# Merging the two edge stages of the third graph layer, with gathered rows parked in DRAM

**Trace summary.** How to read it: one execution, slowest core, us unless ns; L and a number is a source line. 1 busy time by engine, 2 the same in 40 slices (tenths; PEclk the granted TensorE clock), 3 DMA queues, 4 the chain that set the end, 5 groups by cost and what they waited for, 6 DMA issues and landing times. The chain is left out here.

```text
span 6031.4 us, 61146 instructions
## 1 busy us (share of the span) xinstructions
PE 2438.7 (40%) x15195; PEld 2225.1 (37%) x15195; DVE 2034.0 (34%) x5316; ACT 815.0 (14%) x1866; POOL 3299.1 (55%) x3495
## 2 busy tenths in 40 slices
PE   3344444444333333333999733334334222222221
PEld 3233333333323333332999722323333222222220
DVE  3344444444212222223777612222222122222223
ACT  1012111111100000000222201111111101101102
POOL 1655555555466666662111266666665566666664
PEclk6555555555555555555555555555555556655655
DMA  3222222222112222221222212222222334344433
GB/s 81 61 57 61 61 59 61 59 61 61 42 46 47 47 48 47 49 46 39 80 85 84 70 46 56 55 57 60 56 55 54 86 104 117 109 113 117 113 108 88
DMA packets 382812, 414.09 MB, mean 69 GB/s; under 512 B 111946, under 2 KB 281374, under 8 KB 382606
## 3 DMA queue, kind: packets, MB, share of 16 engines
q0 software_dynamic: 108064, 223.66, 15.4%
q1 hardware_dynamic: 268050, 186.77, 11.1%
q10 hardware_dynamic: 6656, 3.21, 0.2%
HBM read 330.84 MB, written 83.80 MB: 69 GB/s over the span
## 5 line engine op out<-in xcount | busy, mean ns | idle before, releaser
L528 POOL DMA_INDIRECT G<-table,IC x3328 | 3150.8, 947 | 1990.4 <-issue 1072.0
L2416 DVE TENSOR_TENSOR_SCAN GW<-BIG,GW,PS 128x512 f32<-128x512 bf16 x208 | 266.2, 1280 | 961.8 <-DMA BIG<-run_mask 653.9
L576 DVE TENSOR_TENSOR BIG<-BIG,PS 128x96 f32 x315 | 79.7, 253 | 1397.8 <-remote 1224.4
L2378 PE MATMUL PS<-IDENT,GW 128*128 128x128 f32 x840 | 188.0, 398 | 873.7 <-issue 576.8
L1318 PE MATMUL PS<-SEL,G 128*128 128x96 f32 x1664 | 370.5, 416 | 386.7 <-DVE SEL L561 222.2
L990 PE MATMUL PS<-SEL,GW 128*128 128x96 f32 x1664 | 386.9, 419 | 323.9 <-issue 154.4
L1318 PEld LDWEIGHTS PS<-SEL,G 128*128 128x128 f32 x1664 | 358.2, 326 | 393.6 <-DVE SEL L561 229.6
L2378 PEld LDWEIGHTS PS<-IDENT,GW 128*128 128x128 f32 x840 | 154.6, 210 | 898.7 <-issue 592.0
L990 PEld LDWEIGHTS PS<-SEL,GW 128*128 128x128 f32 x1664 | 359.7, 323 | 340.6 <-issue 164.3
L2147 PE MATMUL PS<-SEL,G 128*128 128x96 f32 x1664 | 336.4, 387 | 169.6 <-DVE SEL L2187 114.4
L2147 PEld LDWEIGHTS PS<-SEL,G 128*128 128x128 f32 x1664 | 322.0, 297 | 184.2 <-DVE SEL L2187 124.1
(11 more groups left out here) (302 smaller groups left out, 3441.3 us busy)
## 6 DMA issues: line engine op xcount, KB each, us to landing
running_max<-BIG SPq DMA_DIRECT2D x105, 512.0 KB
G<-table,IC POOLq DMA_INDIRECT x3328
ROWS<-edge_places SPq DMA_DIRECT2D x209, 192.0 KB
G<-source_in_block SPq DMA_DIRECT2D x105, 256.0 KB, 3.4
BIG<-run_mask SPq DMA_DIRECT2D x104, 256.0 KB
table<-BIG SPq DMA_DIRECT2D x49, 256.0 KB
BIG<-xT SPq DMA_DIRECT2D x1, 3125.0 KB, 13.1
BIG<-x SPq DMA_DIRECT2D x24, 128.0 KB
```

The lines of the kernel that those rows point to most:

```text
L528: pool.indirect_dma_start(out=G[:, b, u, 0:width], out_offset=None, in_=table, in_offset=bass.IndirectOffsetOnAxis(ap=IC[:, b * U + u:b * ...
L576: v.tensor_tensor(ACC[:, ds(w, W)], ACC[:, ds(w, W)], PS[q][:, 0:W], ALU.add).then_inc(sum_chain, 1)
L2378: last = t.transpose(PS[4 + 2 * q + u // 4][:, (u % 4) * P:(u % 4 + 1) * P], RM[:, q, u * P:(u + 1) * P], IDENT[:])
L2416: v.tensor_tensor_scan(RM[:, q, h * 512:(h + 1) * 512], MB[:, q, h * 512:(h + 1) * 512], PS[2 * q + h][:], before, ALU.min, ALU.max).then_ ...
```

**Timings so far.**

| quantity | us |
|---|---|
| time, median of three | 6019.44 (6019.36 to 6028.87) |
| the profiled execution: time, and its span | 6033.77, 6031.4 |
| busy in the span: POOL, PE, DVE, ACT | 3299.1, 2438.7, 2034.0, 815.0 |
| DMA traffic in the span | 414.09 MB, 69 GB/s |

**Computes.**

```python
# third layer: softmax over the edges that leave a node, sums at the edge's target
idx_j = edge_index[0]
idx_i = edge_index[1]
ei_all = x @ w_i
ej_all = x @ w_j
e = ei_all[idx_i] + ej_all[idx_j]
e = jnp.where(e > 0, e, LEAKY_SLOPE * e)
alpha = _segment_softmax(e.astype(jnp.float32), idx_j, n)
msgs = alpha[:, None] * x[idx_j]
out = jax.ops.segment_sum(msgs, idx_i, num_segments=n)
return jax.nn.relu(out)
...
x = _layernorm(x + _L2_gnn_ref(x, edge_index, L2_gnn_w_i, L2_gnn_w_j), axis=-1)
# fourth layer: one linear map per relation, maximum over the incoming edges
hr = x_src @ weight[r] + bias[r]
msg = jnp.where((rel == r)[:, None], hr, msg)
agg = jax.ops.segment_max(msg, dst, num_segments=num_nodes)
```

**Modification.** The second stage and the small stage between are replaced by one stage, layer2, with two phases. In the first phase the weights and their sums are made as before, but ScalarE applies the weights in eight scaled copies where GpSimd multiplied a matrix. GpSimd gathers feature rows meanwhile; ScalarE, at the end of each turn, issues the store of two gathered groups into a ring in DRAM and writes the next indices. In the second phase SyncE loads the parked rows back, 4 KB per partition, into four landing buffers, while the gathers of the other groups go on at two groups per turn. The inverted sum of an edge is no longer gathered with its row: TensorE picks it with 24 bf16 products per group, and VectorE selects with a compare, a multiply and a reduction. The general branches (for inputs with wide spreads or windows out of order) become stages that are skipped here.

```diff
-        T2 = dram("table2", (NP, D + 1))
+        T2 = dram("table2", (NP, D))
+        SPILL = dram("rows_ahead", (GROUPS, P, U * D))
...
-                    gather_rows(pool, T2, D + 1, ic_ready, opened, gathered, pe_done, 2)
-                    cg.step(v.tensor_tensor(WEP[:, q], NUM[:, ds(k8, U)], G[:, b, :, D], ALU.mult))
...
+            GS = GF[:, 0:RING * L].rearrange("p (b u f) -> p b u f", b=RING, u=U)
+            GSF = GF[:, 0:RING * L].rearrange("p (b l) -> p b l", b=RING)
+            LAND = [ROWSF[:], SELTF[:], PROD[:, 0:L], SIDE[:, 0:L]]
...
+            def spill(act, group, slot, lap):
+                act.wait_ge(gathered[slot], lap * (16 * U) + 16 * U)
+                pass_wait(act)
+                act.dma_start(SPILL[ds(group, 1)].rearrange("o p f -> p (o f)"), GSF[:, slot]).then_inc(kept_rows[slot], 16)
+            def more_indices(act, group, slot, lap):
+                act.wait_ge(gathered[slot], lap * (16 * U) + 16 * U)
+                pass_wait(act)
+                k = act.snap(group * U + 4 * U, min_val=0, max_val=K + AHEAD - U)
+                a.copy(IC[:, slot * U:(slot + 1) * U], SRC[:, ds(k, U)]).then_inc(ic_ready, 1)
+            def sp_group(sp, turn, b):
+                at = turn * RING + b
+                sp.wait_ge(pe_done, at + 1)
+                sp.wait_ge(kept_rows[b], turn * 16 + 32)
+                pass_wait(sp)
+                sp.dma_start(LAND[b], SPILL[ds(at, 1)].rearrange("o p f -> p (o f)")).then_inc(landed[b], 16)
+                sp.wait_ge(lo_hot, at + (GROUPS + 2))
+                pass_wait(sp)
+                sp.dma_start(LOB[:, 1 - b % 2, :], LOD[ds(turn * (RING * L) + (b + 1) * L, L)].unsqueeze(0)
+                             .to_broadcast([P, L])).then_inc(lo_in[1 - b % 2], 16)
...
+                def act_laps(act, first, end, nodes0, nodes1, keep0, keep1, fetch0, fetch1):
+                    with act.Fori(first, end) as lap:
+                        for h in range(2):
+                            turn = lap * 2 + h
+                            if (nodes0, nodes1)[h]:
+                                n, blk = chunk_of(turn)
+                                act.wait_ge(acc_chain, edge(turn, 0) + 1)
+                                copy_sums(act, S, n, blk, 2, False)
+                                root(act, S, n + 1, 2)
+                                write_rows(act, S, n, blk, 2, X, False)
+                                copy_turned(act, S, n, 2)
+                            for j in range(2):
+                                group, slot, round = lap * 4 + 54 + 2 * h + j, (2 + 2 * h + j) % RING, lap + 13 + h
+                                if (keep0, keep1)[h]:
+                                    spill(act, group, slot, round)
+                                if (fetch0, fetch1)[h]:
+                                    more_indices(act, group, slot, round)
+                @block.scalar
+                def _(act):
+                    with act.If(is_streamed(act)):
+                        first_indices(SRC, ic_ready)
+                        start_acts(act, S)
+                        with act.Fori(0, LAPS // 2) as lap:
+                            for h in range(2):
+                                turn = lap * 2 + h
+                                for b in range(RING):
+                                    i, q = edge(turn, b), b % 2
+                                    k8 = act.snap(turn * (U * RING) + (b + 1) * U, min_val=U, max_val=K)
+                                    act.wait_ge(z_ready, i + 2)
+                                    a.activation(WE[:, q, :, 0], ZL[:, q, :, 0], ACT.Exp).then_inc(w_ready, 1)
+                                    act.wait_ge(w_ready, i + 1)
+                                    a.copy(NUM[:, ds(k8, U)], WE[:, q, :, 0])
+                                    act.wait_ge(place_ready, i + 2)
+                                    act.wait_ge(summed, i + 1)
+                                    pass_wait(act)
+                                    for u in range(U):
+                                        ins = a.activation(PLACE[:, q, u, :],
+                                                           PS[3 + 2 * q + u // 4][:, (u % 4) * P:(u % 4 + 1) * P],
+                                                           ACT.Copy, scale=WE[:, q, u, 0:1])
+                                    ins.then_inc(place_copied, 1)
+                                for j in range(2):
+                                    spill(act, lap * 4 + 2 * h + j, 2 * h + j, lap)
+                                    more_indices(act, lap * 4 + 2 * h + j, 2 * h + j, lap)
+                        for j in range(2):
+                            spill(act, 52 + j, j, 13)
+                            more_indices(act, 52 + j, j, 13)
+                        act_laps(act, 0, 1, False, False, True, True, True, True)
+                        act_laps(act, 1, 2, False, True, True, True, True, True)
+                        act_laps(act, 2, 11, True, True, True, True, True, True)
+                        act_laps(act, 11, 12, True, True, True, True, True, False)
+                        act_laps(act, 12, 13, True, True, True, False, False, False)
+                    act.nop()
+                @block.gpsimd
+                def _(pool):
+                    with pool.If(is_streamed(pool)):
+                        with pool.Fori(0, LAPS) as turn:
+                            for b in range(RING):
+                                pool.wait_ge(ic_ready, edge(turn, b) + 1)
+                                pool.wait_ge(kept_rows[b], turn * 16 + 16)
+                                pass_wait(pool)
+                                for u in range(U):
+                                    pool.indirect_dma_start(
+                                        out=GS[:, b, u, :], out_offset=None, in_=T2,
+                                        in_offset=bass.IndirectOffsetOnAxis(
+                                            ap=IC[:, b * U + u:b * U + u + 1], axis=0)).then_inc(gathered[b], 16)
+                    pool.nop()
...
+                def own_sums(q):
+                    for u in range(U):
+                        for r in range(3):
+                            last = t.matmul(PS[7][:, u * NB:(u + 1) * NB], LOT[:, q, u * P:(u + 1) * P],
+                                            RSPLIT[:, r, :], start=r == 0, stop=r == 2)
+                    last.then_inc(own_ready, 1)
+                def pe_group(pe, turn, b):
+                    i, q = edge(turn, b), b % 2
+                    pe.wait_ge(lo_hot, i + (GROUPS + 4))
+                    pe.wait_ge(own_taken, i + 1)
+                    own_sums(1 - q)
+                    pe.wait_ge(sel_ready, i + 1)
+                    pe.wait_ge(landed[b], turn * 16 + 16)
+                    pe.wait_ge(added, i + 1)
+                    for u in range(U):
+                        last = t.matmul(PS[q][:, 0:W], LAND[b][:, u * D:(u + 1) * D], SEL[:, q, u, :],
+                                        start=u == 0, stop=u == U - 1)
+                    last.then_inc(pe_done, 1)
...
+                                pe.wait_ge(place_copied, i + 2)
+                                pe.wait_ge(block_ready, i + 1)
+                                add_group(1 - q)
...
+                def dve_group(dve, regs, turn, b):
+                    i, q = edge(turn, b), b % 2
+                    k = tiles_of(dve, turn, b)
+                    k8 = dve.snap(turn * (U * RING) + (b + 1) * U, min_val=U, max_val=K)
+                    ce = Chain(dve, edge_chain, i * ESTEPS)
+                    window_of(dve, regs[q], turn, b)
+                    dve.wait_ge(own_ready, i + 1)
+                    place_hot(dve, turn * 32 + ((b + 1) // 2) * 16 + (GROUPS // 2 * 16 + 16), 1 - q)
+                    ce.step(v.tensor_tensor(PICK, times(IOTA[:, 0:NB], U), per(HI[:, ds(k, U)], NB), ALU.is_equal))
+                    dve.wait_ge(own_ready, i + 2)
+                    ce.step(v.tensor_tensor(PICK, PS[7][:, 0:U * NB].rearrange("p (u n) -> p u n", u=U), PICK, ALU.mult))
+                    dve.sem_inc(own_taken, 1)
+                    ce.step(v.tensor_reduce(RSUM, PICK, AXX, ALU.add))
+                    ce.step(v.tensor_tensor(WEP[:, q], NUM[:, ds(k8, U)], RSUM, ALU.mult))
+                    dve.wait_ge(pe_done, i + 3)
+                    ce.step(select(q, k))
+                    v.tensor_tensor(SEL[:, q], SEL[:, q], per(WEP[:, q], W), ALU.mult).then_inc(sel_ready, 1)
+                    w = window(dve, regs[1 - q])
+                    dve.wait_ge(pe_done, i + 4)
+                    add_window(dve, w, 1 - q, acc_chain, i + 1)
+                    dve.sem_inc(added, 1)
+                    assert ce.n == ESTEPS
+                def dve_laps(dve, regs, first, end, nodes0, nodes1):
+                    with dve.Fori(first, end) as lap:
+                        for h in range(2):
+                            turn = lap * 2 + h
```

(185 more changed lines are left out.)

281 lines of the change are left out of this document (253 added, 28 removed).

**Effect.** Slower: a run takes 3.1% more time than it did.

The changed kernel takes 6210.23 us (6195.68 to 6222.09, eight runs) against 6022.26 us of the kernel before in the same comparison: ratio 1.0306, 95% interval 1.0291 to 1.0322. It is 3.1% slower, outside the predicted range and on the other side. The profiled execution took 6205.51 us, its span is 6203.7 us.

What follows compares the result with a forecast made beforehand. TensorE was taken to bound the first phase and VectorE the second: 570 + 1190 + about 30 (1790 us) becomes 600 + 745 + 25 (1370 us), 420 us less, giving 5610 us, between 5490 and 5750.

Steps and rivals of the forecast that it cites:

- TensorE is full in the first phase and GpSimd in the second: Kernel before: TensorE busy all 120 us of a first-stage stretch, GpSimd 737 of 1140 us in the second; gathers can run under sums.
- 20 us of gathers and 22 us of sums per turn: First phase: two groups of gathers need 20 us, a turn lasts about 22 us, so the gathers just fit.
- The 30 us allowed for disturbance in the whole first phase: First phase: 30 us added for ScalarE's in-order waits and longer scaled copies, taking about 570 us to 600 us.
- 600 us, 745 us and 25 us for the joint: Forecast times of first phase, second phase and the joint between them after the change, in all 1370 us.
- 29 us per turn of the second phase: Second phase, bound by VectorE: four groups of some 5.2 us, 4 us node work, about 4 us exposed waits; 26 turns.
- the 4 us of exposed waits per turn: Second phase: about 4 us of each 29 us turn was allowed for waits not hidden by other work.
- TensorE's 3.1 us per group: Second phase: TensorE's eight products take 3.1 us, the 24 small ones under 2.3 us, so it runs beside VectorE.
- gathers no longer bind the second phase: Second phase: gathers need 20 us per turn and no longer bind; VectorE does, at about 29 us per turn.
- the added stores and loads through DRAM should fit: Both phases: parking rows in DRAM should fit, since the DMA share was only 0.29 and 0.22 before.
- The way to a slower kernel that was named: ScalarE, waiting in order for gathers between node steps, locks both phases to the old gather pace: about 6070 us, slower at 0.03.
- 120 us on top of 570 and 1190: Terms of the slower case: first phase 570 us plus 120 us of parked traffic, second phase 1190 us.
- slack of a stage bound by gathers: Second stage before: GpSimd has nearly all the work, 737 us of 1140, while TensorE and VectorE mostly wait.

**Why the prediction was wrong.**

The main cause: while GpSimd's gathers run, the other engines nearly stand still, even between instructions that wait for nothing that the profile shows, and the change put the gathers into the phase in which TensorE had no slack. With the 832 gathers left out and everything else kept, the kernel took 5676.82 us, 0.931 of the kernel before, where with them it takes 1.0306 of it; the two phases and their joint fall from 1975 to 1382 us.

- The prediction held that TensorE is full in the first phase and GpSimd in the second, so that they can share the time: this is the step that failed. It took 20 us of gathers and 22 us of sums per turn and let the longer stand. A turn took 36.3 us, since TensorE stood 14.5 us of it, for the most part inside series of products without any wait. The 30 us allowed for disturbance in the whole first phase were 370.
- The compute of both phases was sized nearly right, in the sum partly by luck: 600 us, 745 us and 25 us for the joint were forecast (1370 us); without the gathers they measured 570, 796 and 17 (1382 us). The prediction's 29 us per turn of the second phase make 754 us in 26 turns, not 745. What it had too low there is the 4 us of exposed waits per turn: undisturbed, VectorE stood 7.9 us per turn for one load alone, which SyncE issues after the node store at the end of the turn. TensorE's 3.1 us per group were eight instructions of 387 ns; a group has 16, which overlap and last 2.0 to 3.7 us, so that term held by luck.
- That gathers no longer bind the second phase held, but it too pays: 1000 us with gathers, 796 without. About 75 of these 204 us fall at its start, where 80 gathers went out without a pause and VectorE stood 61.9 us.
- That the added stores and loads through DRAM should fit was right. With both taken out the ratio was 1.031, as with them. The scaled copies of ScalarE (382 ns each, 3.1 us per group) did not bind either: TensorE waited 2.9 us for them in all.
- The way to a slower kernel that was named, ScalarE waiting in order for gathered rows, was given as about 6070 us; its terms (120 us on top of 570 and 1190) make about 6140. Either is not far from the 6210 measured, but by the wrong mechanism: the profile puts 34 us of ScalarE's idle time in both phases down to gathers. ScalarE comes late to the end of a turn because TensorE and VectorE are late (458 us of its idle time in the first phase end with VectorE's scores); then GpSimd, its two groups done after 20 us, idles some 15 us. Handing the ring back one group at a time, in bursts of 10 us, brought the ratio to 1.0162.
- Neither the bytes nor the loop decide: with 64 bytes per row where there were 512 the ratio was 1.030, and with TensorE's loop body halved 1.0323.

The kernel before showed the sign. In its second stage a turn in order of time has this (TensorE, VectorE, ScalarE), while gathers started every 1.25 us from 4003.93 to 4032.62:

```profile
4016.66 2.57 PE L2147 MATMUL PS<-SEL,G 128*128 128x96 f32 x16
4039.90 0.69 PE L684 MATMUL PS<-IDENT,BIG 128*128 128x128 f32 x2 [20.66 <-ACT BIG L674]
```

```profile
4020.18 0.95 DVE L2187 TENSOR_TENSOR SEL<-SEL,PS 128x768 f32<-128x768 f32 x1
4037.58 0.26 DVE L576 TENSOR_TENSOR BIG<-BIG,PS 128x96 f32 x1 [16.45 <-remote]
```

```profile
4037.57 0.20 ACT L2110 COPY IC<-SRC 128x8 int32 x1 [25.39 <-remote]
```

TensorE and VectorE stood for 16 to 21 us during the burst and went on 4 to 7 us after it. In the kernel's own waits, the sum that VectorE began at 4037.58 and the copy that ScalarE began at 4037.57 needed only the products that ended at 4019.23; so both stood with their inputs there, and TensorE waited for them. The prediction read this as slack of a stage bound by gathers. There the standing cost little, because the gathers set the pace anyway.

What holds the engines up inside the chip is not shown. The reading that their instructions come late rests on three facts: the gaps lie between products with no wait, in the first phase the engines run on for 6 to 9 us from the start of a burst, and ScalarE and VectorE end long waits at the same moment, in the turn after the one shown:

```profile
3357.60 2.18 ACT L2364 ACTIVATE BIG<-PS,WE 128x128 f32<-128x128 f32 x8 [5.17 <-DMA BIG<-x]
```

```profile
3357.49 0.49 DVE L2491 TENSOR_SCALAR GW<-GW,PART 128x1024 bf16<-128x1024 bf16 x1 [5.19 <-DMA BIG<-x]
```

The DMA named as releaser was last issued at 1544 us, and the products that ScalarE's copies read had ended at 3345.15, so no wait is known that ended here. That instructions are fetched late from DRAM finds no support in the trace, though. The page of the changed kernel lists two DMA queues for instructions (packets, MB, share), and the DMA view from 3100 to 3500 us, eleven turns with their standing, lists no packet of either:

```profile
q8 instruction: 21, 0.34, 0.0%
q14 instruction: 41, 0.34, 0.0%
```

```profile
q1 hardware_dynamic: 16048, 19.96, 16.8%
q0 software_dynamic: 5728, 11.74, 10.9%
q10 hardware_dynamic: 3168, 11.54, 7.5%
```

Nor does it need DMA traffic at that moment: from 3912 to 3920 us, after the 80 gathers, no DMA packet moved at all, and TensorE still began only one product every 1.4 us (columns: stretch, its length, busy us of PE, PEld, DVE, ACT, POOL, clock, DMA share, GB/s):

```profile
3912.00:3920.00 8.00, 1.01 (x5) 0.63 (x6) 0.00 (x0) 0.00 (x0) 0.00 (x0) 0.50 0.00 0
```

The Trainium skill, on its page "Runtime: NRT & Kernel Launch", section "Instruction fetch mechanics", says that each sequencer fetches its next block of instructions by a DMA queue of its own while it runs the present one. The trace has such queues, but as far as it records them they are silent while the engines stand. The same section of the Trainium skill says that a branch out of the window of fetched blocks forces a fetch. The trace shows no such fetch in these loops, and halving TensorE's loop, 1.0323 against 1.0306, gained nothing.

**What to carry to other kernels.**

Before gathers on GpSimd are moved beside an engine that is full, look in the trace whether the engines really run while gathers do: a stage bound by gathers hides their standing as slack. An overlap of 20 and 22 us per turn gave 36 us, so count on little work beside such gathers. Shorter bursts with pauses lost less (bursts of 8 made the first phase 884 us, bursts of 16 944 us), and an engine that hands buffers back with nothing to pace it let 80 gathers run at once, which cost about 75 us. When a hidden stage turns out no faster, leave the suspected transfers out one kind at a time; here one run without gathers and one without stores and loads settled which of them cost the time.

**What the runs showed of the hardware.**

- Indirect DMAs issued every 1.25 us brought the other engines nearly to a stand, in the bursts of the first phase after 6 to 9 us, with the DMA share at only 0.35 over the stretch: products came 0.5 to 2 us apart instead of 24 in 1.2 us. After bursts of 8 and of 16 this ended 1.5 to 3 us after the last gather, after an unbroken burst of 80 only 12 us after it.
- The starts of the single products lie about 0.7 us or a multiple of it apart (in one turn 3354.68, 3356.78, 3358.89, 3361.01 and 3363.11 us).
- 64 bytes or 512 per row made no difference to it (ratios 1.030 and 1.0306).
- The queues for instructions moved 62 packets in the whole changed kernel and none in 3100 to 3500 us, so the loops ran there without being fetched again, as far as the trace records it.
- With a store of 512 KB into DRAM from ScalarE's queue, the gather that waited for it started under 4 us after the issue, even beside the other traffic.
